# GpSimd prepares the first nine weight slabs in pieces of 384 columns

## The diff under test

The two GpSimd instructions of a slab over 768 columns (as 2 x 384) become two multiplications and two additions of 384 columns each. Both multiplications are issued first, then the additions, each behind its own multiplication. A slab now counts two on the semaphore `gPrep`, and those who wait for it wait for twice the count.

```diff
     def slab_ready(eng, g):
         how, n = PREP[g]
         if how == "pool":
-            eng.wait_ge(gPrep, n)
+            eng.wait_ge(gPrep, 2 * n)
...
             w3 = slabs[slot(q)][:, 0:768].rearrange("p (x c) -> p x c", c=384)
             g.wait_ge(sW[slot(q)], 16)
             g.wait_ge(sSZ[0], 16)
-            g.tensor_tensor(w3, w3, bass.AP(U[0], 0, [[1024, 128], [0, 2], [1, 384]]), ALU.mult).then_inc(gMul, 1)
-            g.wait_ge(gMul, q + 1)
-            g.tensor_tensor(w3, w3, bass.AP(U[0], 512, [[1024, 128], [0, 2], [1, 384]]), ALU.add).then_inc(gPrep, 1)
+            scale = bass.AP(U[0], 0, [[1024, 128], [1, 384]])
+            zero = bass.AP(U[0], 512, [[1024, 128], [1, 384]])
+            for x in range(2):
+                g.tensor_tensor(w3[:, x], w3[:, x], scale, ALU.mult).then_inc(gMul, 1)
+            for x in range(2):
+                g.wait_ge(gMul, 2 * q + x + 1)
+                g.tensor_tensor(w3[:, x], w3[:, x], zero, ALU.add).then_inc(gPrep, 1)
```

## The program it belongs to

```python
x = data                                       # 4 x 2048 x 4096, float32
x = x + 0.5 * ffn(layernorm(x))
x = x + attn(layernorm(x))
x = x + 0.5 * ffn(layernorm(x))

def ffn(x):    # qweight 0..15, one scale and one zero for 128 inputs of an output
    w = (qweight * scales + scaled_zeros).reshape(4096, 4096)
    return x @ w.T + bias
def attn(x):   # 32 x 32 blocks of weight whose mask sums to 0 are dropped
    return x @ (weight * block_mask).T + bias
```

## Where the time went without the edit

| | |
|---|---|
| time, median of 3 (lowest, highest) | 1427.39 us (1426.23, 1428.4) |
| profiled execution: time, span of the slowest core | 1427.75 us, 1425.7 us |
| spans of the 8 cores | 1417.3 to 1425.7 us |
| busy share of the span: TensorE, VectorE, GpSimd, ScalarE | 96%, 69%, 39%, 14% |
| chain that ended last: TensorE, VectorE, DMA | 85%, 6%, 3% |
| window 20 to 53 us: TensorE, VectorE, ScalarE, GpSimd busy | 16.35, 32.49, 20.80, 31.13 us |
| GpSimd `acc<-acc,sq`, 128x256 f32, x218 | mean 805 ns |
| GpSimd `acc<-acc,R`, 128x512 f32, x78 | mean 1314 ns |

### Profiler output for the unedited kernel

One profiled execution on the slowest core, in us unless ns is written; L12 is line 12 of the kernel. 1 busy time (PEld: TensorE's weight loads), 2 busy tenths in 40 slices (PEclk: granted clock), 3 DMA queues, 4 the chain that ended last, 5 costly groups with the idle time before them and its releaser, 6 DMA issues.

```text
span 1425.7 us, 20678 instructions; the slowest of 8 cores (1417.3 to 1425.7 us)
## 1 busy us (share of the span) xinstructions
PE 1365.8 (96%) x6592; PEld 634.8 (45%) x6592; DVE 979.6 (69%) x1255; ACT 204.4 (14%) x386; POOL 551.5 (39%) x755
## 2 busy tenths in 40 slices
PE   2799999999999998999999999999999999999999
PEld 1564444444444433444444444444444444444444
DVE  6957787887777788566666755578756466466556
ACT  4730221212212310011011012110000000000000
POOL 5424366575575611246456456440011111111220
PEclk9899999999999999999999999999999999999999
DMA  9848766566444336545436435452334244343343
GB/s 300 291 121 258 217 183 196 148 203 181 132 120 132 92 51 89 82 66 87 78 58 91 78 53 87 68 85 75 99 116 141 82 140 133 82 148 126 98 117 119
DMA packets 93274, 179.03 MB, mean 126 GB/s; under 512 B 10608, under 2 KB 24304, under 8 KB 93168
## 3 DMA queue, kind: packets, MB, share of 16 engines
q0 software_dynamic: 59184, 101.48, 33.4%
q1 hardware_dynamic: 33984, 76.23, 16.7%
HBM read 163.64 MB, written 21.10 MB: 130 GB/s over the span
## 4 chain that ended last, share of the span: by engine, by line
PE 85%; DVE 6%; issue 4%; DMA 3%; ACT 1%; POOL 1%; SPq 0%; DVEq 0%; POOLq 0%; ACTq 0%
PE ps L693 82%; DMA R<-x_in 1%; PE ps L684 1%; DVE ps L853 1%; DVE xm L901 1%; DMA ring<-wl 1%; DVE stats L932 1%; DMA ring<-ql 1%; DVE ps L855 1%; POOL acc L615 1%; PE psT L666 1%; DVE R L859 1%; PE ps L732 0%; DVE acc L884 0%; DVE nmi L941 0%
## 5 line engine op out<-in xcount | busy, mean ns | idle before, releaser
L693 PE MATMUL ps<-xm,ring 128*128 128x512 bf16 x6004 | 1302.6, 380 | 18.4 <-DVE R L859 6.5
L693 PEld LDWEIGHTS ps<-xm,ring 128*128 128x128 bf16 x6004 | 585.4, 98 | 736.5 <-issue 38.9
L581 POOL DMA_DIRECT2D ring<-ql x253 | 136.9, 544 | 538.8 <-PE ps L693 482.7
L835 DVE TENSOR_TENSOR ring<-ring,U 128x1024 bf16<-128x1024 bf16 (+1 forms) x247 | 194.4, 787 | 198.9 <-DMA ring<-ql 198.3
L827 DVE TENSOR_TENSOR ring<-ring,U 128x1024 bf16<-128x1024 bf16 (+1 forms) x136 | 159.0, 1175 | 142.4 <-DMA ring<-wl 142.0
L838 DVE TENSOR_TENSOR ring<-ring,U 128x1024 bf16<-128x1024 bf16 (+1 forms) x247 | 197.2, 799 | 26.4 <-DVE ring L835 0.9
L615 POOL TENSOR_TENSOR acc<-acc,sq 128x256 f32<-128x256 f32 x218 | 175.5, 805 | 51.6 <-ACT sq L484 47.8
L484 ACT ACTIVATE sq<-R 128x256 f32<-128x256 f32 x218 | 90.8, 417 | 581.6 <-POOL acc L615 573.0
L581 POOL DMA_DIRECT2D ring<-wl x136 | 75.0, 552 | 218.5 <-PE ps L693 205.4
L859 DVE SCALAR_TENSOR_TENSOR R<-ps,bias,R 128x512 f32<-128x512 f32 x127 | 95.3, 751 | 13.2
L606 POOL TENSOR_TENSOR acc<-acc,R 128x512 f32<-128x512 f32 x78 | 102.5, 1314 | 0.9
(11 more groups left out here) (53 smaller groups left out, 256.2 us busy)
## 6 DMA issues: line engine op xcount, KB each, us to landing
ring<-ql POOLq DMA_DIRECT2D x192, 256.0 KB, 2.8
ring<-wl POOLq DMA_DIRECT2D x104, 256.0 KB, 3.9
R<-x_in SPq DMA_DIRECT2D x32, 512.0 KB, 19.8
R<-x_t SPq DMA_DIRECT2D x32, 512.0 KB, 4.6
mb<-mask SPq DMA_DIRECT2D x64, 256.0 KB, 3.6
y<-R SPq DMA_DIRECT2D x63, 256.0 KB, 2.3
ring<-ql POOLq DMA_DIRECT2D x61, 192.0 KB, 2.5
ring<-wl POOLq DMA_DIRECT2D x32, 192.0 KB, 3.4
```

Source lines behind the costliest of these rows:

```text
L581: g.dma_start(out=slabs[slot(q)][:, 0:n], in_=src[16 * PS[i].p + j, :, 0:n]).then_inc(sW[slot(q)], 16)
L693: return t_.matmul(bank(u.bank), weights(i, q, kk, u), xm[:, TOK * kt + 512 * u.h:TOK * kt + 512 * (u.h + 1)], start=start, stop=stop)
L835: v.tensor_tensor(w3, w3, bass.AP(U[u], 0, [[1024, 128], [0, kts], [1, c]]), ALU.mult).then_inc(vMul, 1)
```

## Timing with the edit

New time over old: 0.9961, so close to no change.

The changed kernel takes 1422.25 us (median of 13 runs) against 1428.16 us (median of 13) before. The ratio is 0.9961, with a 95% interval of 0.9952 to 0.9970: faster by 0.39%, or 5.6 us (4.3 to 6.9). Two of the 13 runs on each side, of 1446 us and more, were in a slower state and are left out of the ratio.

The account below looks back on a forecast made before the run. TensorE, busy 96%, closes nearly all of the kernel to the change. Four tiles give back about 4.4 us, a fifth pays up to 1.4: VectorE gains 3 to 4.5, less about half a microsecond; 1424.0 us, range 1421.5 to 1427.0.

Parts of the forecast that it names:

- The mechanism: Beside GpSimd's slab preparation, VectorE waits for a whole GpSimd instruction of 1.63 us; with half-length pieces, at most one piece.
- the three waits: VectorE's nmi and two normalizations in a tile: waits shrink to about 0.3, 0.5, 0.6 us, 1.4 in place of 2.5.
- four tiles: Tiles of the layer norm beside GpSimd's preparation: shorter waits in four of them give back about 4.4 us.
- GpSimd was to end 2 to 7 us later: End of the nine slabs' preparation: GpSimd needs 36 pieces, yields to VectorE more often, and ends some 2 to 7 us later.
- A fifth tile: Next tile of the layer norm, reached by GpSimd's later end: it pays up to 1.4 us.
- loss on the way through TensorE: From the fifth tile's transposes onwards TensorE takes VectorE's gain, with about half a microsecond lost in queueing and clock.
- The way to the other side: Fixed cost lengthens pieces, GpSimd ends beyond 60 us, first matmuls wait for slabs six and seven: 1430 us; slower 0.05.

## Looking back

### Why the prediction was right, and what it sized too small

**The main cause.** While GpSimd prepares the nine slabs, VectorE's `nmi` (a tile's scale, one number a partition) and its two normalizations wait for the end of the GpSimd instruction under way. With instructions of 768 columns (1.63 us) the three of a tile waited 1.42, 0.98 and 0.13 us, and a tile, from the end of one `nmi` to the end of the next, took 9.05 us or more on VectorE. With pieces of 384 columns (0.87 us apart) they wait 0.00, 0.01 and 0.27 us in the last tiles beside GpSimd, and a tile takes 6.97 us. Added up over all tiles, what these instructions lasted beyond the 0.14 us of a free `nmi` and the 0.80 us of a free normalization comes to 8.2 us a core before and 2.2 us after (medians of the eight cores), 6.0 us less. The layer norm at the start ends 5.6 us earlier by the first slab that VectorE prepares behind it (at 77.7 us against 83.3, medians of the eight cores), and the kernel is faster by 5.6 us (ratio 0.9961, interval 0.9952 to 0.9970).

**The mechanism was forecast rightly.** It was that VectorE waits for the whole of a GpSimd instruction, and that shorter ones let it in sooner. The ends showed it before the change: `nmi` ended at 44.17 us, as GpSimd's instruction ended at 44.15. The Trainium skill, page "SBUF — State Buffer", section "Who interferes with whom", says that VectorE and GpSimd share a pair of ports as an exclusive lock. By the same section of the Trainium skill a VectorE instruction with two SBUF inputs contends for it with a GpSimd instruction that reads SBUF, and so does one in a two-port mode, where the second to come fully blocks for the whole of the other's instruction. The traces agree: `nmi`, which reads two tensors, took 1.56 us for 0.14 us of work, and in the other direction a piece of GpSimd's took 1.35 us in place of 0.91 while a normalization ran. The same section of the Trainium skill also says that a VectorE instruction with at most one SBUF input, outside the two-port modes, does not contend; VectorE's statistics, with one input, took 0.68 to 0.70 us in both kinds of stretch.

**It isn't mainly the order.** With instructions of 768 columns in the new order (two slabs' multiplications, then their additions) `nmi` still took 1.39 us, and a tile 8.87 us; the kernel took 1425.79 us, 0.9984 of before (0.9971 to 0.9998). With pieces of 384 columns in the old order, each addition right behind its multiplication, a tile took 7.2 or 7.7 us in turn, and the kernel 1422.47 us, 0.9958 of before (0.9941 to 0.9975).

**The step that was mis-sized: the three waits.** The prediction stepped through one tile and had its three waits shrink to about 0.3, 0.5 and 0.6 us, 1.4 us a tile in place of 2.5. The first tile beside GpSimd came near that on core 6: 0.21, 0.57 and 0.27 us, 1.05 together. The next waited 0.40 us, and the two after it 0.28 or 0.29. What one tile doesn't show is that the tiles differ until the engines fall into step. VectorE's own work between its three waiting instructions is fixed (0.52, 1.12 and 3.31 us from the end of one to the start of the next, before and after), GpSimd's next piece starts as soon as VectorE lets it, and after two tiles or so the same waits come again in each. How long they are depends on where VectorE's work happens to end against the pieces. With 384 columns `nmi` and the first normalization come at the seam of two pieces. With 256 columns, in pieces that start 0.63 us apart, they miss the seams: 0.22, 0.45 and 0.41 us, 7.78 us a tile. So most of the gain is from the length, and the 0.8 us a tile between 256 and 384 columns is luck: the prediction had not looked for a fit. The kernel's time alone doesn't resolve this last part (0.9962 against 0.9961).

**The other terms.** The prediction counted four tiles that each lose the full 2.5 us; the fourth lost only the 1.42 us of its `nmi`, as GpSimd was done by then, so that core 6 had 8.6 us to lose and not 10. GpSimd was to end 2 to 7 us later; it ended 2.6 us later on core 6 (56.0 us against 53.4), 0.55 us of it because it started later. A fifth tile was to pay up to 1.4 us for that; on core 6 it paid 0.01 us. Half a microsecond was allowed for loss on the way through TensorE; that is neither shown nor excluded, since from the first slab behind the layer norm to the end the cores took 1339.0 us before and 1339.7 after in the median, and single cores between 1336 and 1343. So the errors had both signs. The forecast of 3.4 us was 4.4 us of waits given back, less what the fifth tile and TensorE cost; the measured gain of 5.6 us stands beside 6.0 us of waits given back, all tiles counted, and what was lost on the way is too small to be told from the scatter.

**The way to the other side did not come.** Pieces were to be slowed by a fixed cost until GpSimd ends beyond 60 us and TensorE waits for slabs six and seven. A fixed cost is there: pieces of two columns start 0.17 us apart, those of 384 columns 0.87. But GpSimd ended at 56.0 us, and in the first 130 us no core's TensorE shows a wait for a GpSimd instruction, before or after.

**What is left.** With nearly all of the preparation left out the kernel took 1420.62 us, 0.9948 of before (0.9928 to 0.9968), and a tile 6.68 us, only 0.3 us less than with the change. That bounds what GpSimd's preparation can cost: some 6.7 us at the start of the first slab behind the layer norm, of which the change takes 5.6.

### What to carry to other kernels

Where GpSimd works beside a VectorE that is on the critical path, look for tiny VectorE instructions that last as long as GpSimd's, and end with them: cutting GpSimd's instructions in pieces gives VectorE more seams to come in by, at little cost while GpSimd has slack. Work out the new waits by stepping through several tiles with VectorE's fixed stretches, until the same waits come again: one tile isn't enough, since the two engines fall into step only after two or so, and a still shorter piece can fit worse. And check that what waits behind VectorE can take the gain at once.

### What the runs showed that was not expected

The two engines fall into a steady step on every core, though the data arrive at different times: on all eight cores the last tiles beside GpSimd were about 7.0 us apart with pieces of 384 columns, and 7.8 us with pieces of 256. A GpSimd instruction of two columns costs 0.17 us where one of 384 costs 0.87, so five pieces in place of one would cost more than half a microsecond in fixed time alone (an estimate, 4 times 0.17).
